# GpSimd divides the odd heads' exponentials in the layers' attention, VectorE the even heads' alone

**Profile.** The page is one execution under the profiler, slowest core; times in us unless marked ns, Lnnn a source line. Parts: engine busy times, 40 slices in busy tenths (PEclk is TensorE's granted clock), DMA queues, the critical chain, the costliest instruction groups (busy, mean ns, idle before and its releaser), DMA issues.

```text
span 2813.7 us, 68420 instructions
## 1 busy us (share of the span) xinstructions
PE 2682.4 (95%) x23682; PEld 2303.7 (82%) x23808; DVE 2019.9 (72%) x3899; ACT 1713.8 (61%) x4309; POOL 1414.7 (50%) x1337
## 2 busy tenths in 40 slices
PE   6999999968999999997999998999999999899998
PEld 5888888856888888886888886888888888788887
DVE  5666666638888888886755555888888888566664
ACT  3566666536777777775444443777777777444442
POOL 7777777659666666664100004866666666000000
PEclk9999999989999999999999999999999999999999
DMA  1011111021111111111211111111111111222221
GB/s 30 29 34 34 33 33 33 32 80 48 38 36 39 39 39 34 39 39 59 69 56 55 55 57 39 46 39 34 39 39 39 35 38 42 72 78 78 71 78 45
DMA packets 149226, 130.42 MB, mean 46 GB/s; under 512 B 23110, under 2 KB 147304, under 8 KB 149077
## 3 DMA queue, kind: packets, MB, share of 16 engines
q1 hardware_dynamic: 146773, 119.87, 14.1%
q0 software_dynamic: 2304, 8.47, 1.0%
HBM read 77.54 MB, written 50.33 MB: 45 GB/s over the span
## 4 chain that ended last, share of the span: by engine, by line
PE 70%; SPq 2%; DVE 2%; issue 2%; ACT 1%; DMA 0%; POOL 0%; DVEq 0%; ACTq 0%; POOLq 0%
PE const_banks L1292 6%; PE const_banks L1281 6%; PE const_banks L1283 6%; PE const_banks L1294 6%; PE const_banks L1282 6%; PE const_banks L1293 6%; PE const_banks L1375 5%; PE const_banks L1360 4%; PE const_banks L1385 4%; PE const_banks L1348 4%; PE const_banks L1404 3%; PE const_banks L1405 3%; PE const_banks L1406 3%; PE const_banks L1337 2%; PE const_banks L1336 2%; PE const_banks L1335 2%
## 5 line engine op out<-in xcount | busy, mean ns | idle before, releaser
L943 POOL TENSOR_TENSOR attn_qk<-attn_rot_a,attn_rot_b 128x1024 f32<-128x1024 f32 x128 | 364.3, 2846 | 448.3 <-PE const_banks L1348 368.5
L1007 ACT ACTIVATE attn_E<-const_banks,attn_nbias,attn_rn 128x128 f32<-128x128 f32 x1024 | 456.1, 470 | 17.4 <-DVE attn_nbias L1182 17.2
L949 POOL TENSOR_TENSOR attn_rn<-attn_ssm,const_neg_half 128x16 f32<-128x16 f32 x128 | 372.7, 2912 | 16.4 <-DVE attn_ssm L1172 5.5
L930 POOL TENSOR_TENSOR ffn_rstd<-ffn_var,const_neg_half 128x4 f32<-128x4 f32 x32 | 32.3, 1009 | 686.2 <-DVE ffn_var L1107 686.2
L1292 PE MATMUL const_banks<-weights_w_hi,attn_xT_hi 128*128 128x512 f32 x768 | 317.7, 414 | 4.7 <-DVE attn_rot_b L1153 4.1
L1294 PE MATMUL const_banks<-weights_w_hi,attn_xT_lo 128*128 128x512 f32 x768 | 304.0, 396 | 0.0
L1293 PE MATMUL const_banks<-weights_w_lo,attn_xT_hi 128*128 128x512 f32 x768 | 302.4, 394 | 0.0
L1207 DVE SCALAR_TENSOR_TENSOR ffn_gated<-const_banks,weights_b_col,ffn_gate 128x512 f32<-128x512 f32 (+1 forms) x192 | 143.6, 748 | 215.5 <-ACT ffn_gate L1075 208.3
L1281 PE MATMUL const_banks<-ffn_xT_hi,ffn_w_hi 128*128 128x512 f32 x704 | 282.5, 401 | 6.9 <-DVE ffn_xT_lo L1119 5.4
L1283 PE MATMUL const_banks<-ffn_xT_hi,ffn_w_lo 128*128 128x512 f32 x704 | 279.1, 396 | 0.0
L1282 PE MATMUL const_banks<-ffn_xT_lo,ffn_w_hi 128*128 128x512 f32 x704 | 279.0, 396 | 0.0
(11 more groups left out here) (170 smaller groups left out, 7882.8 us busy)
## 6 DMA issues: line engine op xcount, KB each, us to landing
attn_x_<-xa SPq DMA_DIRECT2D x128, 128.0 KB, 2.0
attn_x_res<-xa SPq DMA_DIRECT2D x128, 128.0 KB, 2.1
xb<-attn_x_new SPq DMA_DIRECT2D x128, 128.0 KB, 1.7
ffn_x_<-xb SPq DMA_DIRECT2D x32, 512.0 KB
h<-ident_h SPq DMA_DIRECT2D x64, 128.0 KB, 1.7
xa<-ident_n SPq DMA_DIRECT2D x64, 128.0 KB, 1.7
xa<-ffn_x_new SPq DMA_DIRECT2D x16, 512.0 KB, 3.6
ffn_add<-h SPq DMA_DIRECT2D x16, 512.0 KB, 6.9
```

Source lines behind the costliest of these rows:

```text
L943: pool.tensor_tensor(qk[:, slot].rearrange("p a n -> p (a n)"), rot_a[:].rearrange("p a h d -> p (a h d)"), rot_b[:].rearrange("p a h d -> ...
L949: pool.tensor_tensor(rn[:, slot], ssm[:], c["neg_half"][:], ALU.pow).then_inc(s["rn_done"], 1)
L1007: last = act.activation(E[:, r, i], ps_s[:, r, i * P:(i + 1) * P], ACT.Exp, bias=nbias[:, r, i:i + 1], scale=rn[:, slot, h:h + 1], accum_o ...
```

**Starting point.**

| what | value |
|---|---|
| measured, median of 3 | 2816.48 us (2812.47 to 2817.98) |
| profiled execution | 2815.47 us, span 2813.7 us |
| TensorE busy | 2682.4 us (95%) |
| VectorE busy | 2019.9 us (72%) |
| ScalarE busy | 1713.8 us (61%) |
| GpSimd busy | 1414.7 us (50%) |
| L1132, VectorE divides E, 128x512, x256 | 208.7 us, mean 815 ns |
| L943, GpSimd, 128x1024, x128 | 364.3 us, mean 2846 ns |
| L949, GpSimd, 128x16, x128 | 372.7 us, mean 2912 ns |
| chain that ended last | TensorE 70%, VectorE 2%, GpSimd 0% |

**Reference program.**

```python
# per layer; x: (64 rows, 128 tokens, 256)
h = shift_token(x)                       # second half of the features comes from the token before
q, k, v = split(h @ wqkv, 3)             # 8 heads of 64
q = l2norm(q) * qs;  k = l2norm(k) * ks
q, k = rotary_xpos(q, k)
sim = where(mask, -max, (8 * q) @ k.T)   # 128 x 128 for each head
attn = softmax(sim)                      # exponentials, divided by their sums
x = x + (attn @ v) @ wo
# then the feed-forward part: shift, layer norm, w1, a * gelu(g), w2
```

**Change tried.** VectorE keeps the reciprocals of both halves and the division of the even heads. The division of the odd heads stands at the head of GpSimd's step, before the addition for row t-1, and counts on a semaphore of its own, `en_odd`.

```diff
             "qk_done", "v_done", "q_ps", "k_ps", "qT_done", "kT_done", "s_ps", "top_done", "nbias_done", "exp_done",
-            "rsum_done", "en_done", "e_ps", "et_done", "o_ps", "oT_hi", "oT_lo", "out_ps", "x_done")}
+            "rsum_done", "en_done", "en_odd", "e_ps", "et_done", "o_ps", "oT_hi", "oT_lo", "out_ps", "x_done")}
@@ attention_pool
             def body(t, i, u, on):
                 step = t - L if isinstance(t, int) else None
+                if on(3):
+                    b = t - 3
+                    need(pool, s["rsum_done"], 2 * b + 2)
+                    pool.tensor_tensor(E[:, 1], E[:, 1], rsum[:, 1].unsqueeze(2).to_broadcast([P, HEADS // 2, P]),
+                                       ALU.mult).then_inc(s["en_odd"], 1)
                 if on(1):
                     b, slot = t - 1, (u - 1) % 2
@@ attention_vector
             def normalise(t, r):
                 b = t - 3
                 need(dve, s["exp_done"], 2 * b + r + 1)
-                need(dve, s["en_done"], 2 * b + r - 1)
+                need(dve, s["en_odd" if r else "en_done"], b)
                 dve.reciprocal(rsum[:, r], sums[:, r]).then_inc(s["rsum_done"], 1)
-                need(dve, s["rsum_done"], 2 * b + r + 1)
-                dve.tensor_tensor(E[:, r], E[:, r], rsum[:, r].unsqueeze(2).to_broadcast([P, HEADS // 2, P]),
-                                  ALU.mult).then_inc(s["en_done"], 1)
+                if r == 0:
+                    need(dve, s["rsum_done"], 2 * b + 1)
+                    dve.tensor_tensor(E[:, 0], E[:, 0], rsum[:, 0].unsqueeze(2).to_broadcast([P, HEADS // 2, P]),
+                                      ALU.mult).then_inc(s["en_done"], 1)
@@ attention_tensor
                     for r, dst in ((0, ps_q), (1, ps_k)):
-                        need(pe, s["en_done"], 2 * b + r + 1)
+                        need(pe, s["en_odd" if r else "en_done"], b + 1)
                         for j in range(HEADS // 2):
                             last = pe.transpose(dst[:, j * P:(j + 1) * P], E[:, r, j], c["ident"][:])
                         last.then_inc(s["e_ps"], 1)
```

**Effect.** Run time went up by 0.74%.

After the change the kernel takes 2836.97 us (median; 2835.48 to 2837.88) against 2816.49, a ratio of 1.0074 with a 95% interval of 1.0059 to 1.0089. TensorE ran at the same granted clock (0.99 before and after).

The account below looks back on a forecast made before the run. TensorE was taken to bound the attention at 10.40 us a row; a ring 0.1 us longer over 64 rows, less 1.5 us slack, gives about 5 us a layer, 10 in two, taken as 8: 2825 us, range 2811 to 2848.

Parts of the forecast that it names:

- TensorE sets the pace and VectorE's saved time is worth nothing: Layers' attention: TensorE busy 344.62 of 350 us, 10.40 us a row; taking the 0.69 us division from VectorE shortens nothing.
- VectorE and GpSimd shut each other out for some operations: Attention rows: tiny L1172 takes 0.75 us, ending with addition L943; the even division takes 0.83 us where L953 overlaps it.
- The ring is 10.5 us long: From one rot_a to the next through VectorE and GpSimd: about 10.5 us, 0.1 us over TensorE's 10.40.
- TensorE uses up 1.5 us of slack first, in each layer: Some 1.5 us of slack ahead of TensorE's transposes is used up before the ring's excess shows, leaving about 5 us a layer.
- locks that might fall kindly: VectorE-GpSimd lock in the ring: a kind fall makes the loss less than 10 us in two layers; 8 was taken.
- The other side: a ring that closes under TensorE's row costs nothing: An addition or division 0.15 us shorter closes the ring just under 10.40 us; time stays 2816 us; within 0.2%: chance 0.38.

**Why it became slower, and where the prediction held and missed.**

The main cause: moving the division puts GpSimd into a ring with VectorE that takes 10.56 us a row, where TensorE needs 10.39. 55 steady rows with 0.17 us more in each of two layers are 19 of the 20.5 us. The ring runs rot_a and rot_b, odd reciprocal, GpSimd's division, its addition, VectorE's 128x16 maximum, GpSimd's power, its scaling of k, VectorE's even division, next rot_a. Two of its links are no data dependences: the maximum ends only with the addition (2.00 us for 16 elements a partition, which take 0.17 us at their shortest), and the even division ends 0.55 us after the scaling (1.09 us where it takes 0.69 alone). With all odd heads still divided by GpSimd, and only the scaling kept behind the even division from the ninth row on, the row is back at 10.39 us and the kernel at 2819.6 us.

The prediction was slower, 2825 us in a range of 2811 to 2848. The direction, the range and the ring held; the size was too small, 8 us where 20 came. Of the 12 us that were missing, some 9 stand in the ring, which is longer than TensorE's row by 0.17 us and not by 0.1; the rest stands in what was taken off for slack and for locks.

- *TensorE sets the pace and VectorE's saved time is worth nothing.* Held. A row took 10.39 us before, TensorE was busy 98% of it, and VectorE's busy time rose by 70 us instead of falling. In the one kernel that left the division of two heads out altogether, the time stayed at 2816.6 us as well.
- *VectorE and GpSimd shut each other out for some operations.* Held. It was read from a 0.75 us maximum that ended with the addition and from a 0.83 us division that ended 0.55 us behind the scaling; both grew after the change, to 2.00 and 1.09 us, and ended at the same points. "SBUF — State Buffer", section "Who interferes with whom", of the Trainium skill says that VectorE and GpSimd share one pair of ports under an exclusive lock, which `tensor_scalar` in a two-port mode and `tensor_tensor` with both inputs in SBUF ask for, and `tensor_reduce` does not. The trace agrees: the 128x16 `tensor_scalar` and the division with two SBUF inputs are held, while the reduction of the squares, started during GpSimd's division and running into the addition, takes 1.20 us, as long as the reduction of the scores that follows the addition (1.21).
- *The ring is 10.5 us long.* Nearly: 10.53 to 10.63 us, mean 10.56. Averaged over 39 rows between 800 and 1240 us and counted from the start of rot_a, the addition ends at +5.93 us (+5.9 was said), the scaling starts at +9.05 (+9.0), the even division ends at +10.64 (+10.6). In part that is luck: the addition takes 2.36 us and not 2.22, but it starts at +3.57 and not at +3.7. Of the missed 0.06 most lies in the turn from the addition through maximum and power to the scaling, 3.12 us where 3.07 was allowed. Small as it is, what counts is the part above 10.39 us, which was 0.17 and not 0.1 us: over two layers of 64 rows that is 22 us and not 13.
- *TensorE uses up 1.5 us of slack first, in each layer.* Wrong. The slack was taken ahead of TensorE's transposes. Those of q and k never got to wait for the ring: they start 2.1 to 2.3 us after GpSimd has scaled k in the kernel before, and still 1.3 us after it in the changed one. But the ring also delays ScalarE's exponentials, and behind them its copy of v, which TensorE's product with v needs. Copy and product in the kernel before:

```profile
1008.46 0.61 ACT L1037 ACTIVATE attn_v<-const_banks 128x512 f32<-128x512 f32 x1
...
1009.32 1.09 PE L1360 MATMUL const_banks<-attn_ET,attn_v 128*64 128x128 f32 x16
```

Before, the copy ended 0.23 to 0.25 us ahead of the product (here 1009.07 against 1009.32); after, the product starts 0.10 us behind the copy in every one of the 39 rows (for instance 1003.73 against 1003.63), and from the start of the transposes to it TensorE needs 1.11 us instead of 0.97. Taking these 0.10 us as the least distance, the slack was 0.24 less 0.10, some 0.14 us, and nearly the whole excess shows. Of the 13 us the prediction took off 3 for the slack and 2 for locks that might fall kindly, which left 8.

- *The other side: a ring that closes under TensorE's row costs nothing.* It did not happen, but the mechanism is real and the margin was as thin as said (0.15 us, and 0.17 by the measured ring). With the 0.61 us division of two heads in place of the 1.04 us one the loss is gone (2816.6 us), not halved; without the maximum, which takes 0.18 us out of the ring, it is gone too (2816.7 us), while the kernel before gains nothing from leaving it out (2814.5 us).
- *That a longer ring costs its length* was the expectation of a later run, and it was wrong. With 0.73 us of needless work more for GpSimd in each row the kernel took 2822.6 us, less than the 2837.0 of the change, because the maximum then got its turn ahead of the addition and the even division ahead of the scaling. What the change costs is thus set by which of the two engines asks first, not by the sum of GpSimd's work.

Left open: why the first eight rows of a layer take 81 to 91 us in the different kernels. Where GpSimd's scaling waits for the even division in every row, the trace shows the larger part, the splitting of weights behind the waiting scaling; for the kernel with that wait from the ninth row on and the one with the extra operation, 4 and 7 us above the time before, none was isolated.

**What to carry to other kernels.**

Before moving an elementwise operation from VectorE to GpSimd, list the operations of both that meet in time, look for tiny ones whose time ends with a neighbour on the other engine, and add up the ring from one start of an operation to its next, with these holds as links: it costs only what it is longer than the row of the engine that sets the pace, and then all of it, in every row. Where a ring closes through such a hold, change who asks first (a wait, a tiny operation fewer) before giving up the move. Take the slack at the first place where the pacing engine is fed by anything in the ring, ScalarE's copies among them, not only where the moved operation's own result is used.

**What the runs showed of the hardware that was not expected.**

- More work for GpSimd made the kernel faster by 14 us: 0.73 us a row, placed so that a waiting VectorE operation could slip in between two GpSimd operations (0.37 us for the maximum instead of 2.00). Such a seam is not always open: in an early row of the changed kernel a 128x8 product of VectorE, asked for during GpSimd's division, is not let in before the addition and ends 0.03 us behind it. Why one seam is open and the other not, no run shows.

```profile
655.79 1.05 POOL L940 TENSOR_TENSOR attn_E<-attn_E,attn_rsum 128x512 f32<-128x512 f32 x1
655.99 3.22 DVE L1188 TENSOR_TENSOR attn_nbias<-attn_neg_top,attn_rn 128x8 f32<-128x8 f32 x1
656.78 2.40 POOL L948 TENSOR_TENSOR attn_qk<-attn_rot_a,attn_rot_b 128x1024 f32<-128x1024 f32 x1
```

- GpSimd's power on 128x16 takes 2.91 us, and VectorE's `attn_nbias`, with both inputs in SBUF, runs in 0.17 us in the midst of it (1008.95, between 1007.86 and 1010.77); it lies wholly inside the power in 120 of the 128 rows. So not every GpSimd instruction holds VectorE for its whole length. "SBUF — State Buffer", section "SBUF: two separate sides", of the Trainium skill says that of a GpSimd operation and a VectorE operation with two SBUF inputs the one that starts first gets the shared ports for the whole instruction; for the addition (2.36 us) and the scaling (1.04 us) the trace agrees, for the power it does not, and there the measurement decides.
- A profile books the hold as busy time of the engine that waits as well: the same addition took 2.89 us where VectorE's division was ahead of it, and 2.36 where it was not; VectorE's busy time grew by 70 us with 128 operations fewer.
